# Multiplying some expert pairs by their routing weights on VectorE instead of GpSimd, with another order of all engines

## The edit

Of the 56 multiplications by routing weights (the four shared pairs have none), 12 go to VectorE: the odd pairs of calls 0 and 1 and the last pair of each call. The step `cb` of those pairs then stands in VectorE's program (line 1074 on) and counts a semaphore of its own; the instruction has the same shape and operands. All numbers in `PLAN` are also replaced, so that the order of steps on every engine differs.

```diff
 PLAN = {
-    "prep0": (0, 46, 1, 3, 12, 11, 10, 16, 28, 21, 35, 41, 38),
+    "prep0": (3, 1, 5, 4, 11, 14, 16, 21, 32, 28, 33, 52, 48),
...
-    "warm": (2, 4, 5, 6, 8, 9, 26, 40, 55, 111, 134, 181, 202, 211),
+    "warm": (7, 8, 9, 10, 18, 19, 22, 42, 79, 187, 188, 189, 199, 211),
...
 }
...
 def weighs_on_pool(b):
 
-    return True
+    call, k = all_pairs()[b]
+    return not (call < 2 and b % 2) and k != PAIR_ORDER[CALLS[call][0]][-1]
```

More of the change, by code:

```diff
@@ L66 @@
 PLAN = {
[29 rows of a table removed]
[L96 to L99, removed]
-    "warm": (2, 4, 5, 6, 8, 9, 26, 40, 55, 111, 134, 181, 202, 211),
-    "spread": (45, 49, 53, 59, 60, 63, 68, 78, 74, 86, 81, 90, 95, 98, 113, 127, 147, 146, 149, 152, 151, 154,
[6 rows of a table removed]
-    "pairs": (13, 31, 18, 37, 52, 66, 30, 34, 43, 48, 57, 73, 33, 47, 51, 62, 64, 79, 58, 65, 61, 67, 69, 88,
[21 rows of a table removed]
[29 rows of a table added]
+    "split": (2, 13, 15, 12, 17, 25, 34, 26, 30, 40, 51, 56, 49, 66, 62, 50, 76, 67, 87, 85, 95, 88, 94, 84,
+        126, 130, 128, 148, 137, 134, 177, 169, 156, 204, 171, 216, 173, 251, 232, 269, 261,
+        275, 288, 286),
+    "setup": (197, 489, 502, 499, 518, 510),
+    "warm": (7, 8, 9, 10, 18, 19, 22, 42, 79, 187, 188, 189, 199, 211),
+    "spread": (54, 55, 58, 71, 68, 72, 73, 77, 80, 83, 92, 101, 107, 109, 118, 123, 145, 146, 151, 154, 155,
[6 rows of a table added]
+    "pairs": (24, 41, 45, 43, 6, 69, 37, 46, 53, 59, 61, 78, 44, 47, 57, 60, 39, 90, 65, 75, 64, 74, 89, 97,
[21 rows of a table added]
 }
```

## The computation

```python
x = L0_attn_x                                   # 8 x 512 x 128, float32
x = x + 0.5 * _L0_ffn_ref(_layernorm(x), ...)   # 8 experts of 192, top 2
x = x + _L0_attn_ref(_layernorm(x), ...)        # a Mamba block: scan over time, 16 states
x = x + 0.5 * _L0_ffn_ref(_layernorm(x), ...)
x = x + 0.5 * _L1_ffn_ref(_layernorm(x), ...)   # 8 experts of 256, top 2, and a shared one
x = x + _L1_attn_ref(_layernorm(x), ...)        # Fourier binding, running sum over time
x = x + 0.5 * _L1_ffn_ref(_layernorm(x), ...)

# each expert layer, dense over the experts:
h, g = einsum('nc,ech->neh', xf, W1), einsum('nc,ech->neh', xf, W3)
y = einsum('neh,ehc->nec', silu(h) * g, W2)
out = einsum('nec,ne->nc', y, comb)             # comb: softmax of the top 2, else 0
```

## The kernel as it stood

| | before |
|---|---|
| median of 3 runs | 282.53 us (281.77 to 303.14) |
| the profiled execution | 281.25 us |
| its span, slowest core | 279.5 us (cores: 275.2 to 279.5) |
| TensorE (PE) busy | 238.1 us, 85% |
| VectorE (DVE) busy | 178.4 us, 64% |
| ScalarE (ACT) busy | 160.0 us, 57% |
| GpSimd (POOL) busy | 138.0 us, 49% |
| line 1235, weights on GpSimd | 56 times, 71.7 us |

### Its profile

How to read it: one execution, slowest core, us unless ns; L and a number is a source line. 1 busy time by engine, 2 the same in 40 slices (tenths; PEclk the granted TensorE clock), 3 DMA queues, 4 the chain that set the end, 5 groups by cost and what they waited for, 6 DMA issues and landing times.

```text
span 279.5 us, 4524 instructions; the slowest of 8 cores (275.2 to 279.5 us)
## 1 busy us (share of the span) xinstructions
PE 238.1 (85%) x1398; PEld 192.3 (69%) x1398; DVE 178.4 (64%) x474; ACT 160.0 (57%) x324; POOL 138.0 (49%) x124
## 2 busy tenths in 40 slices
PE   7599999934727749979989999993999999999995
PEld 5598887823304306747738899982999898879994
DVE  1566547446998889999997356344397354865331
ACT  3457566997569862978745534454634467334450
POOL 2007453959726586249720535462227606470562
PEclk9759999995895986999999999999599999999999
DMA  3864531272542422244000000000000000000001
GB/s 67 276 170 137 174 114 38 62 243 62 142 129 69 133 111 78 77 108 118 1 1 2 0 2 0 0 4 0 0 2 1 0 2 1 1 2 0 2 1 38
DMA packets 9512, 16.56 MB, mean 59 GB/s; under 512 B 1288, under 2 KB 2832, under 8 KB 9360
## 3 DMA queue, kind: packets, MB, share of 16 engines
q1 hardware_dynamic: 9488, 16.27, 19.7%
HBM read 15.94 MB, written 0.33 MB: 58 GB/s over the span
## 4 chain that ended last, share of the span: by engine, by line
PE 52%; DVE 15%; ACT 14%; issue 10%; DMA 3%; POOL 3%; SPq 1%; ACTq 0%; DVEq 0%; POOLq 0%
PE y L752 15%; PE flow L673 10%; PE flow L674 9%; PE flow L675 9%; DVE decay L1148 7%; ACT decay L975 4%; PE misc L726 3%; DVE scan L1155 3%; DMA x<-x_dram 3%; POOL val L1235 2%; ACT xn L868 1%; PE m_c L689 1%; PE misc L706 1%; ACT L975 1%; DMA bc_sb<-bc_dram 1%
## 5 line engine op out<-in xcount | busy, mean ns | idle before, releaser
L1235 POOL TENSOR_TENSOR val<-val,spread_w 128x512 f32<-128x512 f32 x56 | 71.7, 1290 | 78.2 <-ACT spread_w L890 50.1
L673 PE MATMUL flow<-xt_hi,w_hi 128*128 128x256 f32 x240 | 78.5, 327 | 4.2 <-DVE w_lo L1002 2.7
L674 PE MATMUL flow<-xt_lo,w_hi 128*128 128x256 f32 x240 | 69.7, 290 | 0.0
L675 PE MATMUL flow<-xt_hi,w_lo 128*128 128x256 f32 x240 | 69.5, 290 | 0.0
L752 PE MATMUL y<-val,w_down 128*128 128x256 f32 x240 | 60.9, 383 | 0.8 <-POOL val L1235 0.6
L1084 DVE TENSOR_TENSOR val<-val,flow 128x512 f32<-128x512 f32 x56 | 38.1, 686 | 33.5 <-PE flow L675 22.4
L673 PEld LDWEIGHTS flow<-xt_hi,w_hi 128*128 128x128 f32 x240 | 47.6, 198 | 8.3 <-DVE xt_lo L1025 5.4
L674 PEld LDWEIGHTS flow<-xt_lo,w_hi 128*128 128x128 f32 x240 | 47.7, 199 | 0.6 <-issue 0.2
L752 PEld LDWEIGHTS y<-val,w_down 128*128 128x128 f32 x240 | 42.0, 190 | 8.1 <-POOL val L1235 2.2
L675 PEld LDWEIGHTS flow<-xt_hi,w_lo 128*128 128x128 f32 x240 | 47.4, 198 | 0.0
L898 ACT ACTIVATE val<-flow 128x512 f32<-128x512 f32 x60 | 35.0, 597 | 21.2 <-PE flow L675 13.5
(11 more groups left out here) (150 smaller groups left out, 293.0 us busy)
## 6 DMA issues: line engine op xcount, KB each, us to landing
bc_sb<-bc_dram SPq DMA_DIRECT2D x32, 256.0 KB, 3.4
stage<-split_dram SPq DMA_DIRECT2D x15, 256.0 KB, 4.8
w_down<-down_dram SPq DMA_DIRECT2D x1, 1152.0 KB, 7.9
w_down<-down_dram SPq DMA_DIRECT2D x1, 768.0 KB, 10.3
sel<-sel_dram SPq DMA_DIRECT2D x1, 288.0 KB, 8.4
stage<-split_dram SPq DMA_DIRECT2D x1, 264.0 KB, 5.9
proj<-proj_dram SPq DMA_DIRECT2D x1, 257.5 KB, 3.4
x<-x_dram SPq DMA_DIRECT2D x2, 128.0 KB, 5.0
```

Source lines behind the costliest of these rows:

```text
L673: nc.tensor.matmul(out, w[0], xs[0], start=True, stop=False)
L674: nc.tensor.matmul(out, w[0], xs[1], start=False, stop=False)
L675: return nc.tensor.matmul(out, w[1], xs[0], start=False, stop=True)
L1235: tt(v, v, spread_of(s), ALU.mult).then_inc(cb_pool, 1)
```

## Forecast, written ahead of the run

TensorE was taken to bound most of the kernel, busy 238.1 of 279.5 us. From 282.5 us, 1.7 us came off for the calls' ends (1 to 2 us), the new order counting nothing: 280.8 us, range 276 to 285.5.

## Timing with the edit

Slower: a run takes 0.71% more time than it did.

The changed kernel takes 285.14 us (median; 283.54 to 285.62), the kernel before 282.96 us in the runs beside it. The ratio of the two is 1.0071, with a 95% interval of 1.0038 to 1.0103: about 2 us slower; the forecast was 280.8 us.

What follows compares the result with a forecast made beforehand.

Steps and rivals of the forecast that it cites:

- the holes from 60 to 100 us: TensorE's largest holes, in the Mamba states, where VectorE is busy 16.9 and 16.8 of 20 us.
- at nothing on average: Whole kernel: the new order of steps, which the rows cannot price, was counted as no gain or loss.
- twelve multiplications take 0.69 us each on VectorE: Moved multiplications: 12 of 1.26 us leave GpSimd, 15 us in all; on VectorE 0.69 us each, 8.3 us in all.
- little of the moved work was on the path: TensorE waits for GpSimd's product only 0.6 us in the whole span, having other pairs' products to do meanwhile.
- 1 to 2 us saved at the calls' ends: Other calls' ends, where the addition to x and next normalisation wait: up to 0.9 us each, two can matter.
- the kernel's end would gain nothing: Last product done at 274.5 us, last down product starting near 275.0 anyhow; saving 0.57 and some 0.3 us gives nothing.
- the waits for the copied sum, 9.4 us: TensorE's waits in three places, 8.4 us in one; taken as why two of the calls' ends can matter.
- The strongest way to the other side: Calls 0 and 1's multiplications among the scans add 4.1 us, shifted waits as much: about 290 us; over 2% slower, 0.11.

## Review

### Why the prediction was wrong

The main cause of the 2 us: the new order puts two of GpSimd's drive products (dt·u times B, one for each state of the scan) behind the power that gives 1/sigma in call 2's normalisation, instead of ahead of it. GpSimd then has four of them in a row just when VectorE does `shift`, the mean times 1/sigma, a product of two SBUF operands of 128x2 elements. `shift` takes 1.25 us instead of 0.15, in the middle of the scans that VectorE works one by one, and the next scan is late by 1.1 us on every core. With those two products alone put back the changed kernel took 282.84 us, 0.9985 (0.9952 to 1.0018) of the kernel before, where the change stood at 1.0071 (1.0038 to 1.0103); with that one turn put into the kernel before, it became slower by 1.0054 (1.0021 to 1.0087). With the order left as it was and one operand of `shift` in PSUM the stop was gone from the trace, 0.67 us from product to scan and not 1.79; the timed runs of that kernel, 1.0058 (1.0023 to 1.0093), do not show the gain.

Putting the two products back gave more than the 1.1 us: 2.4 us by the two ratios, whose intervals are about 1 us to either side, and 1.6 us by the traces from that point on (170.0 to 168.4 us). The rest goes with TensorE's clock. In the changed kernel six of the eight cores spent 10.2 to 13.7 us at 1.2 GHz from there on and took 170.0 to 170.8 us; the other two spent 7.4 us and took 168.7 and 168.9. With the two products put back all eight spent 6.7 to 7.8 us and took 167.8 to 168.8. That the stop brings the lower clock about is not shown: with the multiplications moved and the old order kept, three cores without the stop spent 10.2 to 14.6 us at it.

Point by point:

- That TensorE bounds most of the kernel, and that the holes from 60 to 100 us belong to VectorE and the states: this stands; VectorE is busy 18 of each 20 us there in the changed kernel too. How much of a loss among the scans was still there at the end went with the clock behind it.
- **The step that failed** is that the sum counted the new order "at nothing on average". The order alone, with all 56 multiplications on GpSimd, cost 1.0167, the moves alone 1.0059, and in the whole change the order had a definite price at one place, 1.1 us at `shift`. The trace of the kernel before could have hinted at it: `shift` there took 1.23 us once, at 183 us, under a multiplication on GpSimd, and 0.15 us at 110 us. A diff that reorders two engines asks which instructions now run side by side, not only what each costs.
- That twelve multiplications take 0.69 us each on VectorE: right in the changed kernel for 93 of 96 over all cores (0.68 to 0.71 us); three took 1.27 to 1.69. The row it was read from is a gate product, which has one operand in PSUM, while the moved ones have both in SBUF. With the old order three of the twelve took 1.15 to 1.30 us on every core, as they began while GpSimd worked.
- That little of the moved work was on the path, with 1 to 2 us saved at the calls' ends: the size was near by luck, and only in the new order. With all twelve back on GpSimd in that order the kernel was slower by 1.0167 (1.01 to 1.0234), about 2.7 us more than with them on VectorE, of which the traces name 2.1 us: 1.05 at the end of call 6, 0.42 at the kernel's end, 0.67 ahead of the first scan. The way was another than the one given, at call 6 at least: what is saved there is not the shorter product but that it does not hold up the next normalisation's `shift` (1.21 us with the product on GpSimd, 0.16 with it on VectorE). In the old order the same moves cost 1.0059 (1.0023 to 1.0094).
- That the kernel's end would gain nothing: so in the old order (20.69 us with the product on VectorE, 20.70 with it on GpSimd); 0.42 us in the new one, where three pairs' down products are left for the end and not four.
- That the waits for the copied sum, 9.4 us, were where the calls' ends could gain: they fell to 0.5 us, and the waits for the scans' products rose from 4.1 to 14.1 us. A wait of TensorE said where it stood in that order, not what there was to gain.
- The strongest way to the other side was named in the right stage, but by the wrong way: the early multiplications do not run among the scans (the last starts at 58.1 us, the first scan at 60.4, by the medians). One of call 2 does, at 139.2 us; by the run with the old order it is worth 0.6 us.

What is left open: 0.6 us between the update of x after call 5 and the end (51.2 to 51.8 us), which stays when the two products are put back; the first span's states, from the first scan to the third C product, make up for it, 49.5 us in the kernel before, 48.0 in the changed one and 47.2 with the two products put back, with single cores from 46.3 to 49.6 in the last two. Open are also why six cores of the changed kernel had more time at 1.2 GHz, and about 0.5 us between the two ways to take the stop away.

### What to carry to other kernels

When an order changes, look for instructions whose own duration has changed, not only for idle time: a stop of this kind stands in the trace as a longer instruction, and no list of waits has it. Between two kernels, the time from one event to the next on each core shows a loss of 1 us that a start which varies by 4 us hides. An engine that is idle half the time can still hold up the one that sets the pace, so the place for its work is ahead of a small step that has to wait anyhow, not right behind it.

### What the runs showed of the hardware

A VectorE product of two SBUF operands that began while GpSimd worked on two SBUF operands waited for GpSimd's instruction to end. In the traces of the kernels before and after, over all cores, 24 of 192 `shift` instructions began with 0.3 us or more of a 128x512 multiplication or subtraction on GpSimd still to run; all 24 ended 0.02 us behind it and took 0.32 to 1.26 us, where the other 168 took under 0.17. At call 2 of the changed kernel GpSimd's instruction had begun just 0.02 to 0.03 us earlier, and `shift` waited for the whole of it (1.25 us for 128x2 elements). The scan recurrences, which have one operand in PSUM, began some 640 times under such an instruction, and none took over 0.76 us, the longest of the others too; `shift` with one operand in PSUM took 0.15 us on all eight cores. The Trainium skill, "SBUF — State Buffer", section "SBUF: two separate sides", has this as an exclusive lock on a port pair that VectorE and GpSimd share, taken for the whole instruction by whichever starts first, and counts among VectorE's instructions those with two SBUF inputs against a GpSimd instruction that reads SBUF. The traces agree: 1.25 us with two SBUF operands, 0.15 us with one. They also show the other direction: with the moves alone, 16 of GpSimd's 128x512 subtractions that began while VectorE did a moved multiplication took 1.72 to 1.75 us, where their median is 1.28.
